# Routed expert tiles with the expert's gate and up weights as stationary operand

### Which function is being tuned?

```python
x = x + jnp.tanh(g_xattn[0]) * _L0_xattn_ref(_layernorm(x, axis=-1), ctx_1024, ...)
...
logits = (flat @ router_w).astype(jnp.float32)
probs = jax.nn.softmax(logits, axis=-1)
weights, indices = jax.lax.top_k(probs, TOP_K)
...
g = jnp.einsum('td,edm->tem', flat, wg_r)
u = jnp.einsum('td,edm->tem', flat, wu_r)
h = jax.nn.silu(g) * u
h = h * comb[:, :, None]
out = out + jnp.einsum('tem,emd->td', h, wd_r)
```

### Which lines change?

Gate and up change their operands: the expert's weights become the stationary operand and the turned tokens the moving one, in two groups of four matmuls of 128 columns, each group with its own PSUM bank. The results come out with the middle width on the partitions, so that the middle rows need no turning, and VectorE's product is written straight to the operand of the down matmul. ScalarE copies the expert's weights (128 x 1024) from the table of all experts to one of two fixed buffers one tile ahead, after it has read the expert's number into a register. TensorE reads an expert's number only for the down matmul. TensorE's order within a tile is now: gate, the turnings of the next tile, up, the down matmul of the previous tile.

```diff
-        hid2 = sb("hid2", [P, 2, MID])
         hid_t2 = sb("hid_t2", [P, 2, P])
+        gu_t = sb("gu_t", [P, 2, DC, GATE_UP])
...
-        gu_ps = [ps(f"gu_ps{i}") for i in range(2)]
+        gate_ps = [ps(f"gate_ps{i}") for i in range(2)]
+        up_ps = [ps(f"up_ps{i}") for i in range(2)]
         turn_x = [ps(f"turn_x{i}") for i in range(2)]
-        turn_h = ps("turn_h")
         y_bank = [ps(f"y_bank{i}") for i in range(2)]
...
+            def take_gu(q, k, early):
+
+                expert = act.value_load(tile_expert[0:1, bass.ds(q, 1)], min_val=0, max_val=E_R - 1)
+                if not early:
+                    act.wait_ge(up_done2, q - 1)
+                act.activation(gu_t[:, k % 2, :, :].rearrange("p c m -> p (c m)"),
+                               gu_sb[:, bass.ds(expert, 1), :, :].rearrange("p a c m -> p (a c m)"), ACT.Copy)\
+                    .then_inc(gu_taken, 1)
+
             def step(i, first, last):
...
-                    act.wait_ge(gu_done, q + 1)
+                    act.wait_ge(gate_done2, q + 1)
                     if not (first and k < 2):
-                        act.wait_ge(hid2_done, q - 1)
-                    act.activation(silu_g[:, k % 2, :], gu_ps[k % 2][:, 0:MID], ACT.Silu).then_inc(silu2_done, 1)
+                        act.wait_ge(hid_t_ready, q - 1)
+                    act.activation(silu_g[:, k % 2, :], gate_ps[k % 2][:, 0:P], ACT.Silu).then_inc(silu2_done, 1)
+                    if not (last and k == tiles - 1):
+                        take_gu(q + 1, k + 1, first and k == 0)
                     if k:
                         copy_y(q - 1, k - 1, i, first)
...
                 if not early:
-                    dve.wait_ge(gu_done, q - 1)
+                    dve.wait_ge(up_done2, q - 1)
                 nc.vector.tensor_copy(xg_t[:, k % 2, :, :].rearrange("p c q -> p (c q)"), turn_x[k % 2][:, :])\
                     .then_inc(xg_t_ready, 1)
-
-            def copy_h(q, k, early):
-                dve.wait_ge(h_turned, q + 1)
-                if not early:
-                    dve.wait_ge(y_done2, q - 1)
-                nc.vector.tensor_copy(hid_t2[:, k % 2, :], turn_h[:, 0:P]).then_inc(hid_t_ready, 1)
...
-                    if not (first and k == 0):
-                        copy_h(q - 1, (k - 1) % 2, first and k < 3)
                     if not (last and k == tiles - 1):
                         copy_x(q + 1, k + 1, first and k < 1)
                     dve.wait_ge(silu2_done, q + 1)
+                    dve.wait_ge(up_done2, q + 1)
                     if not (first and k < 2):
-                        dve.wait_ge(h_turned, q - 1)
-                    nc.vector.tensor_tensor(hid2[:, k % 2, :], silu_g[:, k % 2, :], gu_ps[k % 2][:, MID:GATE_UP], ALU.mult)\
-                        .then_inc(hid2_done, 1)
+                        dve.wait_ge(y_done2, q - 1)
+                    nc.vector.tensor_tensor(hid_t2[:, k % 2, :], silu_g[:, k % 2, :], up_ps[k % 2][:, 0:P], ALU.mult)\
+                        .then_inc(hid_t_ready, 1)
...
-            def turn_hidden(q, k, early):
-                pe.wait_ge(hid2_done, q + 1)
-                if not early:
-                    pe.wait_ge(hid_t_ready, q)
-                nc.tensor.transpose(turn_h[:, 0:P], hid2[:, k % 2, :], ident2[:, :]).then_inc(h_turned, 1)
-
-            def gate_up(q, k, expert, chunks):
-                for c in chunks:
-                    ins = nc.tensor.matmul(gu_ps[k % 2][:, 0:GATE_UP], xg_t[:, k % 2, c, :],
-                                           gu_sb[:, bass.ds(expert, 1), c, :].rearrange("p a m -> p (a m)"),
-                                           start=(c == 0), stop=(c == DC - 1))
-                if c == DC - 1:
-                    ins.then_inc(gu_done, 1)
+            def hidden(k, half, done):
+
+                bank = (gate_ps, up_ps)[half][k % 2]
+                for c in range(DC):
+                    ins = nc.tensor.matmul(bank[:, 0:P],
+                                           gu_t[:, k % 2, c, half * MID:(half + 1) * MID],
+                                           xg_t[:, k % 2, c, :], start=(c == 0), stop=(c == DC - 1))
+                ins.then_inc(done, 1)
...
                     pe.wait_ge(xg_t_ready, q + 1)
+                    pe.wait_ge(gu_taken, q + 1)
                     if not (first and k < 2):
-                        pe.wait_ge(hid2_done, q - 1)
-                    gate_up(q, k, expert, (0, 1))
-                    if not (first and k == 0):
-                        turn_hidden(q - 1, (k - 1) % ASTEP, first and k == 1)
-
-                    if k == 0 and not first:
+                        pe.wait_ge(hid_t_ready, q - 1)
+                    hidden(k, 0, gate_done2)
+                    if k:
+                        before = expert_of(tile_expert, q - 1)
+                    elif not first:
                         before = expert_of(prev_expert, q)
-                    gate_up(q, k, expert, (2, 3))
-                    after = expert_of(tile_expert, q + 1) if k < tiles - 1 else None
                     if k < tiles - 1:
                         turn(q + 1, k + 1, i, first and k == 0)
                     elif not last:
                         turn(q + 1, 0, i + 1, False)
+                    hidden(k, 1, up_done2)
                     if not (first and k == 0):
                         down(q - 1, (k - 1) % ASTEP, before, first and k < 3)
-                    before, expert = expert, after
```

More of the change, by code:

```diff
@@ L2302, in routed_experts @@
         xg_t_ready = sem("xg_t_ready")
-        gu_done = sem("gu_done")
+        gate_done2 = sem("gate_done2")
+        up_done2 = sem("up_done2")
+        gu_taken = sem("gu_taken")
         silu2_done = sem("silu2_done")
-        hid2_done = sem("hid2_done")
-        h_turned = sem("h_turned")
         hid_t_ready = sem("hid_t_ready")
@@ L2369, in copy_y @@
                 act.activation(y_sb[:, k, :], y_bank[k % 2][:, :], ACT.Copy).then_inc(y_copied, 1)
+            def take_gu(q, k, early):
[5 more added lines that the diff above has]
+                    .then_inc(gu_taken, 1)
             def step(i, first, last):
-                for k in range(LAST_TILES if last else ASTEP):
+                tiles = LAST_TILES if last else ASTEP
+                for k in range(tiles):
                     q = i * ASTEP + k
-                    act.wait_ge(gu_done, q + 1)
+                    act.wait_ge(gate_done2, q + 1)
                     if not (first and k < 2):
-                        act.wait_ge(hid2_done, q - 1)
-                    act.activation(silu_g[:, k % 2, :], gu_ps[k % 2][:, 0:MID], ACT.Silu).then_inc(silu2_done, 1)
+                        act.wait_ge(hid_t_ready, q - 1)
+                    act.activation(silu_g[:, k % 2, :], gate_ps[k % 2][:, 0:P], ACT.Silu).then_inc(silu2_done, 1)
+                    if not (last and k == tiles - 1):
+                        take_gu(q + 1, k + 1, first and k == 0)
                     if k:
@@ L2383, in step @@
                     copy_y(USED_TILES - 1, LAST_TILES - 1, i, False)
+            act.wait_ge(routed_in, 16 * 4)
+            take_gu(0, 0, True)
             step(0, True, False)
@@ L2427, in _ @@
             loop(dve, step)
-            copy_h(USED_TILES - 1, LAST_TILES - 1, False)
         @block.tensor
@@ L2467, in step @@
             def step(i, first, last):
-                expert = expert_of(tile_expert, i * ASTEP)
                 tiles = LAST_TILES if last else ASTEP
@@ L2487, in step @@
                         turn(q + 1, 0, i + 1, False)
+                    hidden(k, 1, up_done2)
                     if not (first and k == 0):
                         down(q - 1, (k - 1) % ASTEP, before, first and k < 3)
-                    before, expert = expert, after
                 if last:
-                    turn_hidden(USED_TILES - 1, LAST_TILES - 1, False)
+                    before = expert_of(tile_expert, USED_TILES - 1)
                     down(USED_TILES - 1, LAST_TILES - 1, before, False)
             turn(0, 0, 0, True)
-            pe.wait_ge(routed_in, 16 * 4)
             loop(pe, step)
```

### What did one profiled run look like?

One profiled execution on the slowest core, in us unless ns is written; L12 is line 12 of the kernel. 1 busy time (PEld: TensorE's weight loads), 2 busy tenths in 40 slices (PEclk: granted clock), 3 DMA queues, 4 the chain that ended last, 5 costly groups with the idle time before them and its releaser, 6 DMA issues. The chain is left out here.

```text
span 2001.1 us, 40522 instructions
## 1 busy us (share of the span) xinstructions
PE 1921.0 (96%) x12473; PEld 1495.3 (75%) x12474; DVE 1109.1 (55%) x1765; ACT 785.5 (39%) x1558; POOL 1223.4 (61%) x1383
## 2 busy tenths in 40 slices
PE   7799999999999999999999999999879899999898
PEld 6587877878787787877878787786658766666687
DVE  4565565655656566565656556565437633333467
ACT  3345454544545444454544545454432222222000
POOL 2468677776867777677777767775531533332373
PEclk9899999999999999999999999999889999999899
DMA  7764837457493655748375483747135354444697
GB/s 211 202 164 119 242 101 204 136 158 194 116 247 101 186 151 142 213 114 232 106 188 159 130 241 100 214 123 201 52 120 210 125 189 148 145 148 133 172 264 223
DMA packets 171127, 331.39 MB, mean 166 GB/s; under 512 B 20278, under 2 KB 69430, under 8 KB 170438
## 3 DMA queue, kind: packets, MB, share of 16 engines
q1 hardware_dynamic: 154316, 285.79, 50.2%
q0 software_dynamic: 10800, 33.30, 6.0%
q10 hardware_dynamic: 5968, 11.75, 1.7%
HBM read 214.44 MB, written 115.80 MB: 165 GB/s over the span
## 5 line engine op out<-in xcount | busy, mean ns | idle before, releaser
L949 DVE TENSOR_REDUCE neg_max<-score 112x1 f32<-112x750 f32 x508 | 476.9, 939 | 548.3 <-PE score L1258 546.6
L652 ACT ACTIVATE probs_t<-st_pair 125x448 f32<-125x448 f32 x768 | 413.6, 541 | 501.5 <-PE st_pair L1284 498.6
L521 POOL TENSOR_TENSOR acc<-acc,probs_t 125x448 f32<-125x448 f32 x256 | 309.8, 1210 | 53.4 <-ACT probs_t L652 52.2
L1284 PE MATMUL st_pair<-q_stack,k_stack 98*125 98x224 f32 x1536 | 330.6, 298 | 1.4 <-ACT probs_t L652 1.4
L1219 PE MATMUL proj<-ctx_hi,weights 128*128 128x376 f32 (+1 forms) x1024 | 329.3, 347 | 2.1 <-DVE weights L989 2.1
L523 POOL TENSOR_TENSOR acc<-acc,probs_t 125x448 f32<-125x448 f32 x256 | 296.3, 1157 | 20.1
L1284 PEld LDWEIGHTS st_pair<-q_stack,k_stack 98*125 98x125 f32 x1536 | 266.3, 189 | 53.1 <-issue 23.4
L1258 PE MATMUL score<-k_stack,q_stack 96*112 96x512 f32 x1016 | 282.0, 359 | 16.2 <-DVE neg_max L949 9.3
L1229 PE MATMUL proj<-weights,ctx_hi 128*125 128x512 f32 x768 | 247.0, 403 | 0.0
L513 POOL TENSOR_TENSOR acc<-probs_t 125x448 f32<-125x448 f32 x128 | 146.1, 1143 | 163.1 <-PE pv L1337 141.9
L1219 PEld LDWEIGHTS proj<-ctx_hi,weights 128*128 128x128 f32 x1024 | 192.4, 190 | 27.9 <-issue 16.1
(11 more groups left out here) (244 smaller groups left out, 2769.0 us busy)
## 6 DMA issues: line engine op xcount, KB each, us to landing
k_stack<-k_parts SPq DMA_DIRECT2D x192, 375.0 KB, 6.3
ctx_raw<-in_ctx_t SPq DMA_DIRECT2D x64, 375.0 KB, 10.1
k_parts<-k_hi SPq DMA_DIRECT2D x64, 375.0 KB, 6.8
k_parts<-k_lo SPq DMA_DIRECT2D x64, 375.0 KB, 7.3
y_slots<-y_sb SPq DMA_DIRECT2D x71, 256.0 KB, 3.1
q_stack<-q_parts SPq DMA_DIRECT2D x64, 224.0 KB, 5.6
gu_sb<-in_w_gu ACTq DMA_DIRECT2D x4, 2048.0 KB, 15.4
x_in<-in_x SPq DMA_DIRECT2D x16, 448.0 KB, 9.2
```

Of the source, the lines that this page charges most:

```text
L521: nc.gpsimd.tensor_tensor(both, both, tiles(c, p, pair, 0), ALU.add).then_inc(half_added, 1)
L652: act.activation(probs_t[0:KW, (c * PHASES + p) % 2, u % HC, :], st[u % 2][0:KW, 0:2 * L], ACT.Exp)\
L949: nc.vector.tensor_reduce(neg_max[:, h // HC % 2, h % HC, t:t + 1], score_place(b, h, t)[0:QW, 0:S], axis=AX.X, op=ALU.max, negate=True).t ...
L1284: ins = nc.tensor.matmul(st[u % 2][0:KW, k * L:(k + 1) * L], k_stack[0:SHIFTED, h, kt * KW:(kt + 1) * KW], q_stack[0:SHIFTED, h, :], start ...
```

### How long did it take before?

| | us |
|---|---|
| median of 3 runs | 2006.97 |
| lowest and highest run | 1999.45, 2007.42 |
| the profiled execution, its time | 2002.79 |
| its span | 2001.1 |
| TensorE busy (share of the span) | 1921.0 (96%) |
| VectorE busy | 1109.1 (55%) |
| ScalarE busy | 785.5 (39%) |
| GpSimd busy | 1223.4 (61%) |

### Faster or slower?

Change in run time: -1.5%.

| | before | after |
|---|---|---|
| median, us | 2006.8 | 1970.84 |
| lowest and highest run | 1999.45, 2007.42 | 1968.25, 1978.58 |
| the profiled execution: time, span | 2002.79, 2001.1 | 1971.32, 1969.6 |
| TensorE busy | 1921.0 (96%) | 1895.5 (96%) |
| ScalarE busy | 785.5 (39%) | 861.6 (44%) |

The ratio of after to before is 0.9848, with a 95% interval of 0.9825 to 0.9872: the kernel became 1.5% faster.

A forecast was written before the change was run, and what follows sets the result against it. TensorE, together with the hand-over of turned tokens, was taken to bound the routed tiles: 3.58 to 3.27 us a tile, 0.31 less times 71 tiles 22 us, plus 1 us at the tail, gave 1984 us, range 1968 to 2004.

The forecast's parts named there:

- The exchange of operands as arithmetic: Gate/up of a routed tile: sixteen 128-column instructions cost 1.75 to 1.9 us against 1.7 for eight, no saving by themselves.
- the way to a slower kernel that the prediction named: Gate/up: 128-column weight loads cannot hide, sixteen cost 0.19 us each, tile 4.3 us, time 2060 us; slower had chance 0.13.
- the middle turning: TensorE's turning of the middle rows in each routed tile: removed by the change, 0.1 us.
- the tail: Tail of the routed-tile stage: 1 us saved once, besides the saving in the tiles.
- a register read on TensorE or ScalarE: Routed tile after the change: a register read on either engine expected to show in part, tile 3.1 to 3.4 us.
- the prediction's 22 us in the tiles: Routed-tile stage: 0.31 us less per tile, times 71 tiles, 22 us.
- the hand-over wait: Turned tokens through VectorE's copy to the next gate/up matmul: most of this wait removed, within 0.48 us waiting per tile.
- the streaming sum: TensorE per routed tile before: gate/up 1.7 us, down 0.85, turnings 0.45, middle rows 0.1, in all 3.1 us.

### Why was the prediction right, and where its sizes were off?

**The main cause.** TensorE streams about as long per tile as it did, and hardly waits any more. Before, a routed tile took 3.58 us, of which 3.1 us was streaming and 0.48 us waiting; after, it takes 3.14 us on average, of which 1.79 (gate and up), 0.45 (turnings) and 0.85 (down), 3.09 in all, is streaming. The stage of the 71 tiles went from 258.1 to 226.7 us, and these 31.4 us are the whole gain that the traces show (spans of 2001.1 and 1969.6 us). The medians, 2006.8 and 1970.8 us, lie 36.0 us apart; the 4.5 us between is less than either kernel's own runs differ (8 and 10 us), and no row places it.

**Which part of the change took the waits away.** Two parts did, and they overlap. With the turnings moved between the halves of gate/up and nothing else changed, the stage took 237.7 us (20.4 less) and the kernel 1976.8 us; with the operands exchanged and ScalarE's copy, but the old order, 237.1 us (21.0 less) and 1978.8 us. Together they are worth 31.4 us and not 41.4, because both shorten the same hand-over, from the turnings over VectorE's copy to the next gate matmul. The order hides it behind up and down. The exchange shortens it, and it takes the gate/up register reads and addresses off TensorE. What these cost, the kernel before showed when every tile took the gate/up weights of expert 0: without the reads and addresses, turnings to gate took 1.38 us and not 1.47 to 1.50, the first tile of each step lost its extra 0.6 us, and the stage fell by 14.0 us with nothing else done. With the operands exchanged and the old order, the same two things are seen: turnings to gate took 1.39 us, and successive tiles 3.35, 3.26 and 3.27 us (gates at 1702.85, 1706.20, 1709.46 and 1712.73), none with the extra 0.6.

**The exchange of operands as arithmetic: predicted to save nothing, and it nearly does.** The prediction put sixteen 128-column instructions at 1.75 to 1.9 us against 1.7 for eight of 256 columns; they took 0.112 us each, 1.79 in all. So the 21.0 us of the exchange with the old order do not come from the arithmetic but mostly from the waits above. The weight loads hide: eight records of 0.19 us, 1.53 us in sum, lie in 0.97 us. The Trainium skill, "TensorE: Matmul & The Clock Gate", section "Step-by-step: what each phase is for", says that TensorE pulls a weight load ahead of running matmuls when it goes to the background weight buffer; the trace agrees that loads run ahead (up's begin at 1705.85 us, while the turnings' matmuls run until 1706.12), and does not show to which buffer they go. So the way to a slower kernel that the prediction named, loads of 0.19 us one behind the other and 2060 us, did not come about. Dropping the middle turning and shortening the tail are the rest: with these fixed weights and the new order in the kernel before, the stage was 230.7 us, 4.0 us longer than after the change. About 2.2 of these lie behind the last gate/up matmul (6.0 us from its start until the next stage's first matmul with the fixed weights and the new order, 3.8 after), where the prediction had 1 us.

**The term that was mis-sized.** The prediction gave a tile 3.1 to 3.4 us and took 3.27, because it expected a register read on TensorE or ScalarE to show in part. At most 0.05 us of it does: TensorE's one read per tile, for down, stands behind eight queued matmuls, and ScalarE's read, Silu and copy end 0.06 us before the gate's first weight load. The tile came to 3.14 us. The prediction also counted register reads only as a cost of the new kernel. It gave no part of the 0.48 us of waiting in the kernel before to them, and there they took about 0.2 us a tile (14.0 us over 71 tiles), which the change removed. So the prediction's 22 us in the tiles were 29.2 (from the first tile's gate to the last tile's, 250.4 us before and 221.2 after), its 1 us at the tail was 2.2, and the time fell near the lower end of the range of 1968 to 2004 us and not at 1984. The direction, the hand-over wait and the streaming sum were as predicted.

**What stays open.** The two parts that overlap can't be given separate shares: the order is worth 20.4 us in the kernel before and 10.4 us on top of the exchange. Of the register's cost on TensorE, no run separates the read from the address. And of what the end part does with its clock, single traces show only the range, 136.8 to 146.6 us.

### What carries over to other kernels?

An engine that is busy 96% of a span by its records can still wait 13% of a stage (0.48 of 3.58 us a tile in the kernel before): compare the sum of the streaming times with the period of the loop. Where a loop hands a result over another engine and back, put independent work of the bottleneck engine between the two ends first; here moving one block of four instructions gave 20.4 us where the whole change gave 31.4, without new buffers or copies. Register reads and register addresses belong off the bottleneck engine, or behind enough queued work: moving them to an engine with idle time (here with a 1.06 us copy on ScalarE) cost at most 0.05 us a tile, as that engine's own path just stayed inside the loop's period.

### What did the runs show of the hardware that was not expected?

A register read was expected to cost at the place where it stands. What it cost here was split: 0.6 us once per step of four tiles, where several are read, and some 0.1 us in every tile between the end of a wait and the first matmul with a register address. In the kernel before, VectorE's copy ended at 1705.15 us and the first weight load of the gate began at 1705.29, 0.14 us later; with fixed gate/up weights, and with the operands exchanged and the old order, it was 0.05 us (1703.04 to 1703.09, 1702.79 to 1702.84).

At the change of stage TensorE has little to do for some microseconds (in the kernel after, idle for 2.82 us before the first turnings at 1597.18 us), and it came out of that at different clocks. In the kernel after, the granted clock was down to 0.50 (1.2 of 2.4 GHz) as the first gate matmuls ran, and back at 1.00 in the stretch from 1605.3 us:

```profile
1597.00:1599.30 2.30, 0.63 (x4) 0.42 (x4) 0.69 (x1) 1.06 (x1) 1.14 (x6) 0.67 1.05 409
...
1601.30:1603.30 2.00, 2.00 (x11) 2.00 (x10) 0.69 (x1) 1.34 (x2) 0.85 (x2) 0.50 1.02 395
...
1605.30:1607.30 2.00, 2.00 (x15) 1.52 (x14) 0.98 (x2) 1.29 (x2) 1.17 (x2) 1.00 0.06 23
```

In the kernel before it stayed at 1.00 over the same change of stage, though TensorE was idle there for 2.48 us before the first turnings at 1599.43 us:

```profile
1597.00:1599.00 2.00, 0.00 (x0) 0.00 (x0) 0.73 (x2) 0.00 (x0) 0.00 (x0) 1.00 1.04 409
...
1601.00:1603.00 2.00, 1.92 (x8) 1.36 (x8) 0.00 (x0) 0.04 (x1) 1.01 (x1) 1.00 1.01 389
```

So the routed stage of the kernel after began with some 5 us at half the clock or little above it. Its first two tiles took 4.40 and 3.52 us (gates at 1599.33, 1603.73 and 1607.24), 1.6 us more than two of its mean tiles, which the comparison of the stages (226.7 against 258.1 us) already contains. The traces of the other four kernels show 0.50 there too, for 2 us or more.
